# Four layers of attention and feed-forward on one core: routing of the mixture-of-experts stages reworked

**Profile.** How to read it: one execution, slowest core, us unless ns; L and a number is a source line. 1 busy time by engine, 2 the same in 40 slices (tenths; PEclk the granted TensorE clock), 3 DMA queues, 4 the chain that set the end, 5 groups by cost and what they waited for, 6 DMA issues and landing times. The chain is left out here.

```text
span 1778.1 us, 30264 instructions
## 1 busy us (share of the span) xinstructions
PE 1414.1 (80%) x8254; PEld 906.2 (51%) x8270; DVE 1145.8 (64%) x2542; ACT 764.8 (43%) x2267; POOL 592.6 (33%) x573
## 2 busy tenths in 40 slices
PE   3999994567679778996979999975993699975994
PEld 2565652345444353663456666553661466662652
DVE  3788887788659877232647989945335688855224
ACT  2667763344430031430007777731430588831331
POOL 2111110678577313426621111003436100002662
PEclk9999997798889758998988999967996799976997
DMA  7000000000010040782210000411433100311224
GB/s 253 10 9 9 9 3 1 0 1 0 1 48 0 4 142 13 244 275 83 89 53 10 9 9 9 145 58 42 129 107 91 34 24 24 139 65 34 85 81 158
DMA packets 73589, 110.95 MB, mean 62 GB/s; under 512 B 10285, under 2 KB 52976, under 8 KB 73008
## 3 DMA queue, kind: packets, MB, share of 16 engines
q1 hardware_dynamic: 61376, 77.86, 13.4%
q0 software_dynamic: 12144, 32.26, 6.4%
HBM read 87.15 MB, written 23.86 MB: 62 GB/s over the span
## 5 line engine op out<-in xcount | busy, mean ns | idle before, releaser
L524 ACT ACTIVATE l0a_prob<-l0a_ps_s,l0a_neg_max 128x128 f32<-128x128 f32 x512 | 141.1, 422 | 77.8 <-DVE l0a_neg_max L399 77.8
L524 ACT ACTIVATE l2a_prob<-l2a_ps_s,l2a_neg_max 128x128 f32<-128x128 f32 x512 | 141.0, 424 | 55.9 <-DVE l2a_neg_max L399 55.9
L879 ACT ACTIVATE l3a_prob<-l3a_ps_s,l3a_neg_max 128x256 f32<-128x256 f32 x256 | 104.5, 482 | 31.0 <-DVE l3a_neg_max L802 28.3
L399 DVE TENSOR_REDUCE l0a_neg_max<-l0a_ps_s 128x4 f32<-128x512 f32 x128 | 81.9, 684 | 38.0 <-PE l0a_ps_s L617 37.9
L370 POOL TENSOR_TENSOR l2a_k_head<-l2a_kT,head_of_row 128x512 f32<-128x512 f32 x32 | 32.6, 1041 | 179.2 <-ACT l2a_kT L505 179.2
L399 DVE TENSOR_REDUCE l2a_neg_max<-l2a_ps_s 128x4 f32<-128x512 f32 x128 | 82.1, 683 | 13.5 <-PE l2a_ps_s L617 13.4
L802 DVE TENSOR_REDUCE l3a_neg_max<-l3a_ps_s 128x2 f32<-128x512 f32 x128 | 84.3, 682 | 8.3 <-PE l3a_ps_s L930 8.0
L1516 PE MATMUL l1a_ps_y<-l1a_kv,l1a_tap 128*128 128x512 f32 x192 | 84.2, 601 | 3.7 <-POOL l1a_kv L1488 3.7
L179 POOL TENSOR_TENSOR ln_rstd<-ln_var_eps,minus_half 128x16 f32<-128x16 f32 x8 | 23.4, 2920 | 190.8 <-POOLq L150 125.0
L407 DVE COPY l2a_probT<-l2a_ps_t 128x512 f32<-128x512 f32 x128 | 82.1, 683 | 5.2 <-PE l2a_ps_t L626 5.1
L370 POOL TENSOR_TENSOR l0a_k_head<-l0a_kT,head_of_row 128x512 f32<-128x512 f32 x32 | 32.6, 1041 | 155.5 <-ACT l0a_kT L502 155.5
(11 more groups left out here) (453 smaller groups left out, 3612.4 us busy)
## 6 DMA issues: line engine op xcount, KB each, us to landing
l1f_w_gu<-in_l1f_w_gu SPq DMA_DIRECT2D x32, 352.0 KB
expert_results<-l2f_y_sb SPq DMA_DIRECT2D x47, 128.0 KB, 1.7
l1f_w_d<-in_l1f_w_d SPq DMA_DIRECT2D x32, 176.0 KB
expert_results<-l1f_y_sb SPq DMA_DIRECT2D x32, 128.0 KB
l2f_w_gu_all<-in_l2f_w_gu SPq DMA_DIRECT2D x1, 4096.0 KB, 13.9
l3f_w_gu_all<-in_l3f_w_gu SPq DMA_DIRECT2D x1, 4096.0 KB, 14.1
l3f_got<-expert_results SPq DMA_DIRECT2D x16, 256.0 KB, 5.4
x_rows<-in_x SPq DMA_DIRECT2D x8, 256.0 KB, 4.6
```

What stands on the lines that cost most here:

```text
L399: dve.tensor_reduce(neg_max[:, j, :], ps_s[j][:, :].rearrange("p (r k) -> p r k", r=R), AX.X, ALU.max, negate=True).then_inc(max_done, 1)
L524: last = act.activation(prob[4 * c + j][:, r * P:r * P + P], ps_s[j][:, r * P:r * P + P], ACT.Exp, bias=neg_max[:, j, r:r + 1])
L879: last = act.activation(prob[4 * c + j][:, m * D:m * D + D], ps_s[j][:, m * D:m * D + D], ACT.Exp, bias=neg_max[:, j, m:m + 1])
```

**Old kernel.**

| | us |
|---|---|
| median of 3 runs | 1786.81 (1785.67 to 1788.71) |
| the profiled execution | 1779.87 |
| its span | 1778.1 |

**Task.**

```python
x = x + L0_xattn(layernorm(x), ctx)   # 32 heads, grouped keys
x = x + L0_ffn(layernorm(x))          # quantised, Hadamard transform
x = x + L1_xattn(layernorm(x), ctx)   # gated long convolution
x = x + L1_ffn(layernorm(x))          # 32 experts, 4 per token, capacity 128, shared expert
x = x + L2_xattn(layernorm(x), ctx)
x = x + L2_ffn(layernorm(x))          # 16 experts, 2 per token, shared expert
x = x + L3_xattn(layernorm(x), ctx)
x = x + L3_ffn(layernorm(x))          # 8 experts, 2 per token
```

```python
# L1: rms norm with weights, softmax over 32, top 4, at most 128 tokens per expert
x1 = w_norm * h * rsqrt(mean(h*h) + 1e-6)
w, sel = top_k(softmax(x1 @ w_router), 4)
# the pos-th token of its expert (in token order) is kept if pos < 128
y = silu(x1 @ w_gate[e]) * (x1 @ w_up[e]) @ w_down[e]
out = h + sum(w * y over kept pairs) + sigmoid(x1 @ w_sg) * shared(x1)
# L2: softmax(h @ Wr.T + bias), top 2, weights divided by their sum, no capacity
# L3: top 2 of h @ gate, softmax over the two
```

**Change tried.** All of it is in `moe_ffn`, but for the clearing in `hadamard_ffn` (L0F) and the helper `keep_busy`.

- **L1F pushes too.** POOL scatters L1F's results by pair, SP loads them back with 16 plain transfers of 512 KB, eight ahead. Pairs over the capacity are written by nobody, so L0F clears the whole result array (65 tiles of 128 rows) with one transfer. L1F gets eight `xin` buffers. Before the loads SP goes through the expert weights' loads.
- **Front.** Unrolled; max and index are found per tile on the raw logits; ACT writes one copy of the turned tile. In L1F ACT normalises, DVE only applies the rms weights, and the residual is rescaled by ACT later (`rescale`: two steps between early steps, 14 behind the last one and before the first expert tile). Five of L1F's early shared steps go into the front, behind the turns of tiles 6, 8, 10, 12 and 14.
- **Routing.** The softmax leaves the path; weights are worked out behind `tokens`. `chosen` comes from adds. The owner chain and `from_slot` go behind the row marks. The marks' products with token tile number and pair number are ACT's, one activation per token tile (and K for the pair numbers); the row marks are K compares per tile with four buffers. The decode is shorter where results are pushed.
- **Fillers.** PE gets `keep_busy` products, whose output nobody reads: eight before the wait for the router's weights in all three stages, one per tile in the fronts of L2F and L3F, ten before their first expert tile.

```diff
-MAX_SLOTS = 48 * P
+MAX_SLOTS = (4 * B + 1) * P
...
+def keep_busy(pe, core, out, n):
+
+    for _ in range(n):
+        pe.matmul(out[:, 0:W4].rearrange("p (r k) -> p r k", r=4), core.identb[:, :],
+                  core.identb[:, :].unsqueeze(1).broadcast_to([P, 4, P]), start=True, stop=True)
...
+            sp.wait_ge(zeroed, 1)
+            sp.dma_start(core.results[:, :].rearrange("(n p) d -> p n d", p=P),
+                         core.zeros[:, :].unsqueeze(1).broadcast_to([P, 4 * B + 1, D])).then_inc(core.cleared, 16)
...
-    push = final
+    push = final or bool(capacity)
     NG = GOT if push else RING
+    NS = 3 if push else 2
+    XR = 2 * RING if push and capacity else RING
...
-        bounds = (0, (early_steps + 2) // 3, max(3 * FS // 2, min(2, early_steps)), early_steps)
+        in_front = 5 if FS > 1 else 0
+        bounds = (in_front, in_front + (early_steps + 4) // 6, max(10 * FS // 6, min(2, early_steps)), early_steps)
...
+            if capacity:
+                over_ring(sp, load, NT, RING, 2)
+                load_down(NT - 1, (NT - 1) % RING)
             if push:
...
                 if j == 0:
                     pool.wait_ge(to_done, 1)
+                    pool.wait_ge(core.cleared, 16)
...
-                if j >= RING:
-                    pool.wait_ge(in_turned, j - (RING - 1))
+                if j >= XR:
+                    pool.wait_ge(in_turned, j - (XR - 1))
...
+            for t in range(B):
+                if t + 2 < B:
+                    row(t + 2)
+                if t:
+                    rank(t - 1)
+                if t >= 2:
+                    name_experts(t - 2)
+                keep_logits(t)
+                dve.drain()
...
+                dve.tensor_tensor(chosen[:, B:, :], onehot[:, :, 0, :], onehot[:, :, 1, :], ALU.add).then_inc(chosen_done, 1)
...
-                dve.tensor_scalar(in_tile[:, 1, :, :], in_tile[:, 0, :, :], row_of[:, :], None, ALU.mult)
-                dve.drain()
...
-                dve.tensor_tensor(marks, marks, tile_nos, ALU.mult).then_inc(tile_marked, 1)
...
-                dve.tensor_tensor(in_row[u][:, :, :], lane[:, :].unsqueeze(1).broadcast_to([P, K, P]),
-                                  slot_row[:, t, :].unsqueeze(2).broadcast_to([P, K, P]), ALU.is_equal)\
-                   .then_inc(row_marked, 1)
+                dve.tensor_scalar(in_tile[:, 0, :, :], marks[:, :, :], row_of[:, :], None, ALU.mult)\
+                   .then_inc(row_scaled, 1)
+
+            def mark_rows(t):
+                if t >= RING:
+                    dve.wait_ge(tokens_put, t - (RING - 1))
+                for k in range(K):
+                    last = dve.tensor_scalar(in_row[t % RING][:, k, :], lane[:, :], slot_row[:, t, k:k + 1], None,
+                                             ALU.is_equal)
+                last.then_inc(row_marked, 1)
...
+            if not push:
+                dve.tensor_copy(from_slot[:, :, :], spot[:, :, :]).then_inc(from_done, 1)
+            if not capacity:
+                dve.tensor_tensor(past[:, :, :], tile_no[:, :].unsqueeze(2).broadcast_to([P, NT, E]),
+                                  ends[:, :].unsqueeze(1).broadcast_to([P, NT, E]), ALU.is_ge)
+                dve.drain()
+                dve.tensor_reduce(owner[:, :], past[:, :, :], AX.X, ALU.add)
...
             dve.wait_ge(tokens_put, B)
...
+            for n in range(bounds[0], bounds[2]):
+                early_step(n)
+                if rms and n < bounds[1]:
+                    rescale(n - bounds[0])
+
+            act.wait_ge(tile_marked, 1)
+            with nc.allow_low_precision(reason="whole numbers under 256"):
+                if push:
+                    for k in range(K):
+                        last = act.activation(in_tile[:, 2, k::K, :], marks[:, k::K, :], ACT.Copy, scale=float(k + 1))
+                    last.then_inc(pair_marked, 1)
+                for t in range(B):
+                    act.activation(in_tile[:, 1, t * K:t * K + K, :], marks[:, t * K:t * K + K, :], ACT.Copy,
+                                   scale=float(t)).then_inc(time_marked, 1)
+            for n in range(bounds[2], early_steps):
+                early_step(n)
+            if rms:
+                for t in range(bounds[1] - bounds[0], B):
+                    rescale(t)
...
+            keep_busy(pe, core, ps_u[0], 8)
+            pe.wait_ge(w_in, 16 * n_loads)
+            turn_row(0, 0)
+            for t in range(B):
+                keep_busy(pe, core, ps_u[0], 0 if in_front else 1)
+                if t + 1 < B:
+                    turn_row(t + 1, t + 1)
+                if front_step(t) == 0:
+                    pe.wait_ge(sw_in, 16 * (3 + (shared % P > 0)))
+                if front_step(t) is not None:
+                    shared_gu(front_step(t))
+                route(t)
...
-            pe.wait_ge(tile_marked, 1)
+            pe.wait_ge(row_scaled, 1)
+            if push:
+                pe.wait_ge(pair_marked, 1)
             for t in range(B):
+                pe.wait_ge(time_marked, t + 1)
                 pe.wait_ge(row_marked, t + 1)
...
                 pe.wait_ge(owner_done, 1)
                 pe.wait_ge(ew_in, 32)
+                keep_busy(pe, core, ps_u[0], 10)
```

More of the change, by code:

```diff
@@ L123, in __init__ @@
         self.early = ctx.enter_context(ExitStack())
+        self.zeros = self.sb("zeros", [P, D], F32, self.early)
         self.ffn_raw = [self.sb(f"ffn_raw{n}", [P, KC * FF], F32, self.early) for n in range(3)]
@@ L1593, in moe_ffn @@
         rows = sb("rows", [P, B, D])
-        xT1 = [sb(f"xT1_{u}", [P, KC, P]) for u in range(2)]
+        xT = sb("xT", [P, KC, T] if shared else [P, KC, 2 * P])
         router = sb("router", [P, KC, NL])
@@ L1625, in moe_ffn @@
         y_sb = [sb(f"y_sb{r}", [P, D]) for r in range(RING)]
-        got = [sb(f"got{r}", [P, K, D]) for r in range(NG)]
         if capacity:
@@ L1886, in _, with rank, name_experts @@
-            for t in range(B):
-                dve.max(top[:, t, :], ranked[:, t, 0:E])
-            dve.drain()
-            for t in range(B):
-                dve.max_index(top_i[:, t, :], top[:, t, :], ranked[:, t, 0:E])
+                    dve.tensor_copy(logit[:, t, :], ps_r[t % 2][:, 0:NL]).then_inc(l_done, 1)
+            def rank(t):
+                dve.max(top[:, t, :], logit[:, t, 0:E])
+            def name_experts(t):
+                dve.max_index(top_i[:, t, :], top[:, t, :], logit[:, t, 0:E])
@@ L1947, in _ @@
                 dve.tensor_tensor(place[:, :, :], ps_p[:, 0:B * E].rearrange("p (t e) -> p t e", t=B),
                                   base[:, :].unsqueeze(1).broadcast_to([P, B, E]), ALU.add)
+                dve.drain()
+                where = place[:, :, :]
+            for k in range(K):
+                dve.tensor_tensor(at_place[:, :, k, :], onehot[:, :, k, :], where, ALU.mult)
             dve.drain()
-            for k in range(K):
-                dve.tensor_tensor(onehot[:, :, k, :], onehot[:, :, k, :], place[:, :, :], ALU.mult)
@@ new lines, in _ @@
+            dve.wait_ge(e_done, 1)
+            if top_softmax:
+                dve.tensor_reduce(red[:, :], weight[:, :, :], AX.X, ALU.add)
+            else:
+                dve.tensor_reduce(red[:, :], prob[:, :, :], AX.X, ALU.add)
+            dve.drain()
+            dve.reciprocal(red[:, :], red[:, :])
+            dve.drain()
+            if not capacity:
+                dve.tensor_tensor(weight[:, :, :], weight[:, :, :], red[:, :].unsqueeze(2).broadcast_to([P, B, K]), ALU.mult)
+            else:
+                dve.tensor_tensor(fits[:, :, :], fits[:, :, :], red[:, :].unsqueeze(2).broadcast_to([P, B, K]), ALU.mult)
@@ L2018, in _ @@
+            if renorm:
                 dve.drain()
[L2019 to L2022 removed]
+                dve.tensor_reduce(red[:, :], weight[:, :, :], AX.X, ALU.add)
+                dve.drain()
+                dve.tensor_scalar(red[:, :], red[:, :], 1e-9, None, ALU.add)
+                dve.drain()
+                dve.reciprocal(red[:, :], red[:, :])
+                dve.drain()
+                dve.tensor_tensor(weight[:, :, :], weight[:, :, :], red[:, :].unsqueeze(2).broadcast_to([P, B, K]), ALU.mult)
@@ L2120, in _, with norm, copy_xT, early_step @@
         def _(act):
-            def tile(t, r):
+            def norm(t):
+                if t >= 2:
+                    act.wait_ge(row_done, t - 1)
+                act.activation(xn[t % 2][:, :], core.xt(t), ACT.Identity, bias=shift[:, t:t + 1],
+                               scale=core.rstd[:, t:t + 1]).then_inc(normed, 1)
+            def copy_xT(t):
                 act.wait_ge(xT_put, t + 1)
-                if after(t, 2):
+                if not shared and t >= 2:
                     act.wait_ge(l_put, t - 1)
-                if shared:
-                    act.activation(xT[:, :, bass.ds(t * P, P)], ps_x[r % 2][:, :].rearrange("p (c t) -> p c t", c=KC),
-                                   ACT.Copy)
```

(25 more changed lines are left out.)

286 lines of the change are left out of this document (136 added, 150 removed).

**After the run.** Faster: a run takes 1.9% less time than it did.

The changed kernel takes 1750.0 us (median of 9 runs, 1745.6 to 1763.7) against 1786.2 (10 runs). The ratio of the means is 0.9809 (95% interval 0.9782 to 0.9835): it is faster, and whether by 2% stays open. The medians differ by 36 us where 55 were forecast. The profiled execution took 1746.7 us with a span of 1744.9, 33.2 less than the span before.

The account below looks back on a forecast made before the run. The prediction took PE to pace fronts and experts, a DVE-PE chain the routing, and waits for POOL's gathers L1F's tail; -24.5 (L1F), -17.5 (L2F) and -13.5 (L3F) make -55.5 from 1786.8: 1731 us, range 1717 to 1753.

Parts of the forecast that it names:

- L1F's expert loop: L1F's experts with POOL scattering between gathers, 2.6 us a pair: +0.5 us, from 0 to +3.
- POOL bounds the experts: Rival: above 4.2 us per scatter and gather, POOL paces L1F's loop and the kernel is slower; chance 0.03.
- the start of the experts: L1F's experts start 1 us earlier (6 earlier to 2 later), with tokens at 701, 2.5 us earlier.
- the small compare: L1F routing's 128-column row-mark compare: 0.13 us each, 64 taking 8.3 us in place of 11.99 us of marks.
- The front of L1F: L1F's front, taking in five early shared-expert steps, ends at 668 us, 13 us later than before.
- The tail: L1F's tail, with plain loads replacing 64 gathers: 93 us for 117, -24 us (-19 to -25.5).
- L1F in sum: All L1F terms, start of experts, expert loop and tail: -24.5 us (-18 to -31).
- L3F: L3F's front, routing and first experts together: -13.5 us with a warm front, -3 cold.
- L2F: L2F's front, routing and first experts together: -17.5 us with a warm front, -3 to -6 cold.
- fillers don't warm a front: Rival: L2F's and L3F's fronts stay at clock 0.50; both cold 1753 us, one 1742; chance 0.27.
- The clearing of the results: L0F's write of 8.5 MB of zeros: 31 us of transfer, price 0 because covered; if not hidden, at most 1762.
- two cold fronts: Range's upper end: L2F's and L3F's fronts both stay at half the clock, giving 1753 us.

Follow-up runs that it names:

- e1: Changed kernel with L1F's gathers back to four xin buffers: its 32 result copies span 93.1 us (changed kernel 90.8), total 1751.9 us.
- e7: Changed kernel with a separate place for each of L1F's 32 result tiles: copies span 90.6 us (changed kernel 90.8), total 1760.0 us.
- e3: Changed kernel loading only 4 KB of each L1F expert weight from the fifth expert on: copies span 93.7 us (changed kernel 90.8), total 1746.5 us.
- e9: Changed kernel with a second gather in place of each L1F scatter: copies span 90.1 us (changed kernel 90.8), total 1756.6 us.
- e10: Changed kernel with L1F's token gathers replaced by plain SP loads, POOL only scattering: copies span 77.0 us (changed kernel 90.8), total 1726.6 us.
- e8: Changed kernel with L1F's results gathered instead of scattered (eight buffers, later additions) and rescales early: loop 85.1 us, tail 130 us, total 1775.0 us.
- e12: Kernel of e4 with sixteen xin buffers, sixteen gathers ahead of the first scatter: copies span 100.2 us, median 1749.6 us, ratio 0.9802 to the kernel before.
- e4: Changed kernel with L1F's 14 rescales moved ahead of the last two early shared steps: total 1737.3 us against the changed kernel's profiled 1746.7.
- e5: Changed kernel without any filler products: fronts of L2F and L3F 17.3 us each, total 1767.2 us against the changed kernel's profiled 1746.7.
- e6: Changed kernel without the one filler per tile in the L2F and L3F fronts, other fillers kept: fronts 17.0 and 17.3 us, total 1758.6 us.
- e2: Changed kernel with L1F's results stored plainly by SP, not scattered: copies span 78.8 us (changed kernel 90.8), total 1733.7 us.

**Why the forecast was too large.**

**The step that failed is L1F's expert loop**, put at +0.5 us (0 to +3): it costs +14.3, measured on the result copies. I had the price of POOL's pair right, 2.6 us, and took it for harmless because it was so near the 2.5 us of a tile and eight buffers were some 10 us of lead. The rival "POOL bounds the experts" set its threshold at 4.2 us per pair for a slower kernel, and that pair time was never reached; but the loop loses time well before POOL is slower than PE by any amount that buffers could not absorb. e1 and e7 show that neither buffer ring matters, e3 that the weight stream does not, e9 and e10 that it takes two indirect transfers per tile, and the starts of e8 and e12 that one is enough while POOL issues without a pause. Inside the stalls it is PE's signals that come late. Why they do stays open: none of the runs shows a releaser, and none makes POOL pause between its transfers.

**Second, the start of the experts**, put at -1 us: it is +4.5 (721.5 for 717.0 at ACT's first copy of gathered rows), 0.5 of which the stage brings with it. The tokens come at 705.4 instead of 701. Two terms were mis-sized. I let the first 4 us of the rescales lie beside the gather; they lay behind the last early step, all 6.97 on the path, and e4 takes 6.5 of them away. And the small compare, put at 0.13 us between bounds of 0.10 and 0.19, is 0.18 (11.50/64), so that the marks save 0.5 us instead of 3.7. The choice of the low end was the error: 128 columns cost almost a quarter of the old 512. The sum has a gap besides: the terms named between `place` and the tokens take 8.9 from 28.1 us, which leaves 19.2, and the prediction writes 22.5; it took 24.1 (681.3 to 705.4).

**What held.** The front of L1F ends 15.5 us later (13 forecast), `chosen` follows it by 5.0 us (6.3). The tail is 92 us (93), with PE's waits gone; from the last result copy to the last addition it is 22.9 us shorter (24). L1F in sum, from DVE's clearing of `chosen` at its start to the last addition, is 3.2 us shorter instead of 24.5: +4.0 to the first copy of gathered rows, +1.4 from there to the first result copy, +14.3 and -22.9. The range given for it, -18 to -31, was too narrow by its own terms: their high ends, +2, +3 and -19, make -14.

**L3F** saves 16.8 us (13.5): the front 6.7 with its first tile (4.2), `chosen` 3.1 as forecast, from there to the tokens 4.0 (3.9), the start of the experts 2.2 (2.4). **L2F** saves 14.2 (17.5): the front 6.7 (4.5), front to counts 12.9 to 5.7 us as forecast (-7), but counts to tokens only 2 us less (4.4), because two steps of DVE that take 0.17 us elsewhere took 1.28 and 1.20, and nothing at the first expert tile. Rows of the changed kernel:

```profile
1190.88 1.26 POOL L1829 TENSOR_TENSOR l2f_s_hT<-l2f_s_up,l2f_s_act 128x512 f32<-128x512 f32 x1 [19.19 <-ACT l2f_s_up L2174]
1190.89 1.28 DVE L1948 TENSOR_SCALAR l2f_tiles<-l2f_tiles 128x16 f32<-128x16 f32 x1
...
1195.27 1.26 POOL L1829 TENSOR_TENSOR l2f_s_hT<-l2f_s_up,l2f_s_act 128x512 f32<-128x512 f32 x1 [3.12 <-ACT l2f_s_up L2174]
1195.37 1.20 DVE L1979 TENSOR_SCALAR l2f_slot_tile<-l2f_spot 128x32 f32<-128x32 f32 x1
...
1206.93 3.64 PE L169 MATMUL l2f_ps_u<-identb 128*128 128x512 bf16 x10 [1.85 <-issue]
...
1213.19 2.07 PE L2377 MATMUL l2f_ps_g<-l2f_w_gu_all,l2f_xinT 128*128 x4 [0.21 <-issue]
```

Each of the two long steps runs beside a multiplication of POOL for the shared expert and ends 0.03 or 0.04 us after it. e4 and e10 show the same pairs. In the kernel before, one of these multiplications (1212.78 to 1214.04) lay beside another step, a cast of 32 columns that took 0.74 us and ended 0.03 us after it. That points to POOL as what holds them; no run moves one of the two away. The ten fillers began at half the clock. It was 0.50 from 1206.9 to 1209 us, 1.00 from 1210.6 to 1212, when PE had little to do, and 0.50 again from 1213.2 to 1215.3, so that the first gate products took 2.07 us as before the change. In L3F the same ten fillers worked: its first gate products took 1.98 us, where they took 3.76.

**The clock** went the way of the forecast in the profile, and the rival (fillers don't warm a front) came true in single executions, at its price: 22.4 us in e7 and e9 is 4.5 over the old front, where I had +6. The slowest of the nine runs, 1763.7, may be such an execution; it has no profile. That transposes do not count as PE-busy in the same way, as the Trainium skill says ("TensorE: Matmul & The Clock Gate", Part 4: PE-mode transpose), agrees with e5 and e6: PE was busy almost without a gap through both fronts (at least 16.84 of 17.00 us), and the clock stood at 0.50 to 0.53. The narrow router products stood among the transposes there, and no run separates the two.

The sum by stages is then -3.2 for L1F, -14.2 for L2F, -16.8 for L3F, and +1.0 for what lies around them in these two profiles, the 33.2 us between the spans. The clearing of the results shows nowhere; its transfer landed after 26.0 us (31 estimated).

**Luck.** 1750.0 lies inside the range of 1717 to 1753, but not on the way that the prediction gave for its upper end. That end stood for two cold fronts. Both were warm in the profile, and L2F and L3F together saved the 31.0 us forecast, one 3.3 less and the other 3.3 more than its term. What took the time up to 1750 is L1F, 21 us short of its term, most of it in the loop that was priced at +0.5.

**What to carry to other kernels.**

Price an engine that issues transfers not only by whether it keeps up but by whether it ever pauses: two indirect transfers of 1.3 us per tile of 2.5 us cost 0.45 us a tile here, one cost 0.02 to 0.07 (e10, e2), and nine in a row at the loop's start 6.8 us at once (e8). When work moves to an idle engine, look where in that engine's order its idle time lies; the same 14 instructions cost 6.5 us behind a wait and almost nothing ahead of it. The fronts of transposes ran at the full clock here with a wide product per tile and at half without; in two of eleven profiles L3F's front stayed at half with it too.

**What the runs showed of the hardware that was not expected.**

While POOL issues indirect transfers without a pause, steps that wait for a product of PE start late without a releaser in the profile: DVE and SP together 3.89 us after it in e12, with ACT idle up to 5.98 us, and 1.5 to 3.2 us late at nine places of the changed kernel's loop. They do not always go on when POOL stops; at 727.64 us of e12 it was still issuing. In L1F's loop this adds 14 us in the changed kernel and 13.6 with gathers alone (e9).

A compare of 128 columns in bf16 costs 0.18 us when 64 follow each other without a wait. Steps of DVE on 16 or 32 columns took 1.2 to 1.3 us instead of 0.17 at two places of L2F, each beside a multiplication of POOL of 1.26 us. And with identical code a front can run at either clock: 11.9 us in nine profiles, 22.4 in two.
